# Expert stage of a graph and mixture-of-experts kernel: 128-token blocks against pairs of blocks with f16 halves

### Which function is being tuned?

```python
def reference(x, src, dst, edge_weight, weight, b, router_w, w1, b1, w2, b2):
    h = layernorm(x) @ weight                                   # 3125 x 256
    x = x + segment_sum(edge_weight[:, None] * h[dst], src, 3125) + b
    tokens = layernorm(x)
    probs = softmax(tokens @ router_w.T)                        # 8 experts
    rw, re = top_k(probs, 2)
    rw = rw / maximum(rw.sum(-1, keepdims=True), 1e-12)
    combine = zeros(3125, 8).at[rows, re].set(rw)
    out = tokens
    for e in range(8):
        out = out + combine[:, e:e+1] * (gelu(tokens @ w1[e] + b1[e]) @ w2[e] + b2[e])
    return x + out
```

### What was edited?

The unit of norm, routing and experts becomes a pair of blocks, 256 tokens; aggregation stays by block of 128, two blocks in the 8 slots of one turn, four slots each. There are 13 pairs, the last with 53 tokens. An expert's up runs 3 slots, its down 4 and its addition 5 slots behind the start of the pair's turn (`UP, DOWN, ADD`), so that experts run across turns. Up's matmuls have 256 moving columns. The gelu output is scaled and rounded to f16 on ScalarE (`hp` high half), VectorE makes the low half, and down is three f16 products with `w2` split into halves, which is done once ahead of the block stage in the place of `w1s`. The scales for that come from sums taken by ScalarE, with a chain of small VectorE operations (`bounds`, `scales`) between the sort's batches. The bias matmul becomes two f16 products of 512 columns for a pair. `weigh` writes both selection matrices of a group of chunks in one operation, and the last group has 2 chunks in place of 4. The diff, cut to its core (removed lines of the turns are those of the kernel above):

```diff
+        w2p = w1s[:, :, :].rearrange("p a n -> p (a n)").bitcast(f16).rearrange("p (s e c n) -> p s e c n", s=2, e=NE, c=KC)
...
-        x2T = wide[:, 3, :, :].rearrange("p a (c n) -> p a c n", c=KC)
-        hT = wide[:, 4, :, :].rearrange("p a (c n) -> p a c n", c=KC)
-        x2p = wide[:, 5, :, :].bitcast(f16).rearrange("p a (r c n) -> p a r c n", r=2, c=KC)
-        sm = sb("sm", [P, 2, 64])
+        x2T = wide[:, 2, :, :].rearrange("p a d -> p (a d)").rearrange("p (c n) -> p c n", c=KC)
+        acc = wide[:, 3:5, :, :]
+        x2p = xt[:, 0:4, :].rearrange("p a d -> p (a d)").bitcast(f16).rearrange("p (a r c n) -> p a r c n", a=2, r=2, c=KC)
+        hp = xt[:, 4:8, :].rearrange("p a d -> p (a d)").bitcast(f16).rearrange("p (a r c n) -> p a r c n", a=2, r=2, c=KC)
+        hT = xt[:, 8:12, :].rearrange("p a d -> p (a d)").rearrange("p (a c n) -> p a c n", a=2, c=KC)
...
+            with eng.Fori(0, 4) as i:
+                turn(i * 2 + 2, 0, True, True, True)
+                turn(i * 2 + 3, 1, True, True, True)
+            for t in range(10, NT):
+                turn(t, t % 2, True, True, True)
+            turn(NT, NT % 2, False, True, True)
+            turn(NT + 1, (NT + 1) % 2, False, False, True)
+
+
+        UP, DOWN, ADD = 3, 4, 5
...
+        def hidden_at(s, lag, t):
+
+
+            return (t - 1, s - lag, 1) if s >= lag else (t - 2, s + NE - lag, 0)
...
+            dve.wait_ge(s_b2hi, 4)
+            for g in range(2):
+                rows = slice(32 * g, 32 * g + NE)
+                v.scalar_tensor_tensor(b2p[rows, 1, g, :], b2s[rows, :], fac[rows, 7:8], b2p[rows, 0, g, :], ALU.mult, ALU.subtract)\
+                 .then_inc(s_b2lo, 1)
+            dve.wait_ge(s_hi2, 1)
+            for e in range(NE):
+                v.tensor_tensor(w2p[:, 1, e, :, :], w2s[:, e * KC:(e + 1) * KC, :], w2p[:, 0, e, :, :], ALU.subtract).then_inc(s_split2, 1)
...
+            def weigh(b, q, g):
+
+                n = columns(b, g)
+                if n > 0:
+                    dve.wait_ge(s_eq, SG * b + g + 1)
+                    w = recd[:, q, 1:3, g * J:g * J + n][:, :, None, :].to_broadcast([P, 2, P, n])
+                    v.tensor_tensor(S[:, q, :, g, :, 0:n], equal[:, g, None, :, 0:n].to_broadcast([P, 2, P, n]), w, ALU.mult).then_inc(s_S, 1)
...
+            def low_hidden(t, e):
+
+                n = width(t)
+                dve.wait_ge(s_hhi, NE * t + e + 1)
+                v.scalar_tensor_tensor(hp[:, e % 2, 1, :, 0:n], hT[:, e % 2, :, 0:n], fac[:, 5:6], hp[:, e % 2, 0, :, 0:n],
+                                       ALU.mult, ALU.subtract).then_inc(s_hl, 1)
...
+            def add_expert(t, q, e):
 
                 if e == 0:
-                    dve.wait_ge(s_comb, b + 1)
-                dve.wait_ge(s_y, NE * b + e + 1)
-                wait(dve, s_yacc, (NE + 1) * b + added(e))
-                n = tokens(b)
-                v.scalar_tensor_tensor(acc[0:n, q, :], py[e % 2][0:n, 0:D], sm[0:n, q, 56 + e:57 + e], acc[0:n, q, :],
-                                       ALU.mult, ALU.add).then_inc(s_yacc, 1)
+                    dve.wait_ge(s_comb, t + 1)
+                    dve.wait_ge(s_res, t + 1)
+                dve.wait_ge(s_y, NE * t + e + 1)
+                wait(dve, s_yacc, (NE + 1) * t + added(e))
+                n = BL if last_pair(t) else P
+                for a in blocks(t):
+                    ins = v.scalar_tensor_tensor(acc[0:n, q, a, :], py[e % 2][0:n, a * D:(a + 1) * D], comb[0:n, q, 32 * a + e:32 * a + e + 1],
+                                                 acc[0:n, q, a, :], ALU.mult, ALU.add)
+                ins.then_inc(s_yacc, 1)
...
+                for s in range(NE):
+                    now[0] = s
+                    if s == 0 and ahead:
+                        take_apart(t * 2 + 1, 1)
+                    if s == 4 and ahead:
+                        take_apart(t * 2 + 2, 0)
+                    if s == 0 and mid and not last_pair(t - 1):
+                        take_sum(t * 2 - 1, 1, t - 1)
+                    if s == 4 and agg:
+                        take_sum(t * 2, 0, t)
+                    select_next()
+                    u, e, old = hidden_at(s, DOWN, t)
+                    if mid if old else exp:
+                        low_hidden(u, e)
+                    if s == 3 and ahead:
+                        rest_of_hot(t * 2 + 1, 1)
+                    if s == 7 and ahead:
+                        rest_of_hot(t * 2 + 2, 0)
+                    if mid and s == 0:
+                        statistics(t - 1)
+                    if mid and s == 3:
+                        top_logit(t - 1)
+                        residual(t - 1, 1 - q)
+                    if mid and s == 4:
+                        probabilities(t - 1)
+                    if mid and s == 6:
+                        low_weights(t - 1)
+                    u, e, old = hidden_at(s, ADD, t)
+                    if mid if old else exp:
+                        add_expert(u, q if not old else 1 - q, e)
+                    if mid and s == 7:
+                        add_bias(t - 1, 1 - q)
+                    if mid and s == 0:
+                        newton(1)
+                    if mid and s == 1:
+                        newton(2)
+                        apply_norm(t - 1)
+                    if mid and s == 2:
+                        low_tokens(t - 1, 1 - q)
+                    if mid and s == 4:
+                        combine(t - 1, 1 - q)
+                    while now[1] < len(todo) and todo[now[1]][0] <= s:
+                        select_next()
+            turns(dve, turn)
...
+                if n == NS - 4:
+                    act.wait_ge(s_scaled, 1)
+                    act.wait_ge(s_where, 1)
+                    a.copy(w1p[:, 0, :, :, :].rearrange("p e c n -> p (e c) n"), w1s[:, :, :]).then_inc(s_hi, 1)
             cells_out(NS - 1, (NS - 1) % 2)
-            act.wait_ge(s_scaled, 1)
-            act.wait_ge(s_where, 1)
-            a.copy(w1p[:, 0, :, :, :].rearrange("p e c n -> p (e c) n"), w1s[:, :, :]).then_inc(s_hi, 1)
+            act.wait_ge(s_fac2, 1)
+            act.wait_ge(s_sums2, 4)
+            a.mul(w2s[:, :, :], w2s[:, :, :], fac[:, 6:7]).then_inc(s_scaled2, 1)
+            for g in range(4):
+                rows = slice(32 * g, 32 * g + NE)
+                a.mul(b2p[rows, 0, g % 2, :], b2s[rows, :], fac[rows, 7:8]).then_inc(s_b2hi, 1)
+            act.wait_ge(s_split, NE)
+            act.wait_ge(s_scaled2, 1)
+            a.copy(w2p[:, 0, :, :, :].rearrange("p e c n -> p (e c) n"), w2s[:, :, :]).then_inc(s_hi2, 1)
 
...
+            def hidden(t, e):
+
+                n = width(t)
+                act.wait_ge(s_h1, NE * t + e + 1)
+                wait(act, s_hl, NE * t + e - 1)
                 for m in range(KC):
+                    ins = a.activation(hT[:, e % 2, m, 0:n], ph[e % 2][:, m * 2 * P:m * 2 * P + n], ACT.Gelu,
                                        bias=b1T[:, e * KC + m:e * KC + m + 1], scale=fac[:, 3:4])
                 ins.then_inc(s_gelu, 1)
+                act.wait_ge(s_gelu, NE * t + e + 1)
+                wait(act, s_y, NE * t + e - 1)
+                a.mul(hp[:, e % 2, 0, :, 0:n], hT[:, e % 2, :, 0:n], fac[:, 5:6]).then_inc(s_hhi, 1)
+
+            def turn(t, q, agg, mid, exp):
+                ahead = agg and not last_pair(t)
+                for s in range(NE):
+                    if mid and s == 2:
+                        copy_tokens(t - 1, 1 - q)
+                    if mid and s == 3:
+                        copy_logits(t - 1)
+                    if ahead and s == 2:
+                        round_hot(t * 2 + 1, 1)
+                    if ahead and s == 6:
+                        round_hot(t * 2 + 2, 0)
+                    if mid and s == 5:
+                        copy_weights(t - 1)
+                    u, e, old = hidden_at(s, UP, t)
+                    if mid if old else exp:
+                        hidden(u, e)
+                    if mid and s == 3:
+                        exponentials(t - 1)
             turns(act, turn)
...
-            def up(b, q, e):
+            def transpose_weights(t, q):
+                pe.wait_ge(s_comb, t + 1)
+                pe.wait_ge(s_x2Tc, t * 2 + 2)
+                t_.transpose(ptr[:, 0:P], comb[:, q, :], ident[:, :]).then_inc(s_cT, 1)
+
+            def bias(t):
+                pe.wait_ge(s_cTlo, t + 1)
+                for r in range(2):
+                    ins = t_.matmul(ptr[:, 0:2 * D], lhsT=combT[:, :], rhs=b2p[:, r, :, :].rearrange("p a d -> p (a d)"), start=(r == 0), stop=(r == 1))
+                ins.then_inc(s_yb, 1)
+
+            def up(t, q, e):
                 if e == 0:
-                    pe.wait_ge(s_x2lo, b + 1)
-                wait(pe, s_gelu, NE * b + e - 1)
+                    pe.wait_ge(s_x2lo, t + 1)
+                    if isinstance(t, int) and t == 0:
+                        pe.wait_ge(s_split, NE)
```

(74 more changed lines are left out.)

### Where does the old version spend its time?

How to read it: one execution, slowest core, us unless ns; L and a number is a source line. 1 busy time by engine, 2 the same in 40 slices (tenths; PEclk the granted TensorE clock), 3 DMA queues, 4 the chain that set the end, 5 groups by cost and what they waited for, 6 DMA issues and landing times.

```text
span 718.3 us, 17139 instructions
## 1 busy us (share of the span) xinstructions
PE 615.7 (86%) x5484; PEld 506.7 (71%) x5484; DVE 538.0 (75%) x1789; ACT 326.5 (45%) x821; POOL 441.9 (62%) x465
## 2 busy tenths in 40 slices
PE   2669558755067999999999999999999999999996
PEld 1321436644035888888898888888888888888873
DVE  8999987873645778877777777887777777788563
ACT  1582234433002444555555554455455555444563
POOL 6450088787577777776767666666666766676000
PEclk9765688997566999999999999999999999999999
DMA  9800011110133333333333333333333333333000
GB/s 259 268 1 0 3 45 42 51 42 29 28 103 104 105 113 113 112 111 96 111 103 103 88 103 96 103 96 103 103 96 103 103 99 92 92 108 104 9 9 12
DMA packets 45981, 62.15 MB, mean 87 GB/s; under 512 B 19939, under 2 KB 34872, under 8 KB 45944
## 3 DMA queue, kind: packets, MB, share of 16 engines
q0 software_dynamic: 18352, 46.26, 21.9%
q1 hardware_dynamic: 25778, 15.22, 7.5%
q10 hardware_dynamic: 1814, 0.20, 0.2%
HBM read 53.77 MB, written 7.89 MB: 86 GB/s over the span
## 4 chain that ended last, share of the span: by engine, by line
PE 69%; POOL 14%; DVE 8%; issue 5%; DMA 2%; ACT 1%; POOLq 0%; SPq 0%
PE py L1287 25%; PE ph L1278 18%; PE pagg L1213 15%; POOL rec_scratch L557 11%; DVE posf L749 3%; PE pagg L1225 3%; PE pmisc L1267 2%; POOL stage L582 2%; PE pmisc L1125 1%; PE pmisc L1258 1%; PE pagg L1233 1%; DMA stage<-h_scratch,gidx 1%; PE ptr L1251 1%; ACT wide L1096 1%; DVE w1p L722 1%
## 5 line engine op out<-in xcount | busy, mean ns | idle before, releaser
L582 POOL DMA_INDIRECT stage<-h_scratch,gidx x342 | 333.4, 975 | 142.4 <-issue 96.9
L1096 ACT ACTIVATE wide<-ph,b1T,fac 128x128 f32<-128x128 f32 (+1 forms) x400 | 157.9, 452 | 225.7 <-PE ph L1278 216.5
L1287 PE MATMUL py<-w2s,wide 128*128 128x256 f32 (+1 forms) x800 | 211.2, 387 | 3.5 <-ACT wide L1096 3.5
L1278 PEld LDWEIGHTS ph<-wide,w1p 128*128 128x128 f16 x2400 | 148.5, 98 | 30.2 <-ACT wide L1096 1.6
L1278 PE MATMUL ph<-wide,w1p 128*128 128x128 f16 (+1 forms) x2400 | 164.4, 218 | 0.0
L1213 PE MATMUL pagg<-stage 128*128 128x256 f16 x1026 | 152.4, 281 | 10.5 <-DMA stage<-h_scratch,gidx 9.7
L950 DVE SCALAR_TENSOR_TENSOR wide<-py,sm,wide 128x256 f32<-128x256 f32 (+1 forms) x200 | 96.0, 480 | 76.6 <-PE py L1287 75.1
L1287 PEld LDWEIGHTS py<-w2s,wide 128*128 128x128 f32 (+1 forms) x800 | 134.2, 188 | 20.2 <-ACT wide L1096 4.2
L1213 PEld LDWEIGHTS pagg<-stage 128*128 128x128 f16 x1026 | 106.8, 115 | 20.4 <-issue 11.7
L557 POOL DMA_INDIRECT rec_scratch<-cellrow,placeof x56 | 79.3, 1416 | 61.5 <-ACT cellrow L1027 44.8
L864 DVE TENSOR_TENSOR stage<-stage,recd 128x512 f16<-128x512 f16 x250 | 98.6, 420 | 2.4
(11 more groups left out here) (233 smaller groups left out, 709.9 us busy)
## 6 DMA issues: line engine op xcount, KB each, us to landing
stage<-h_scratch,gidx POOLq DMA_INDIRECT x342
xt<-in_x SPq DMA_DIRECT2D x1, 3072.0 KB
h_scratch<-hs SPq DMA_DIRECT2D x24, 128.0 KB, 1.7
out<-wide SPq DMA_DIRECT2D x24, 128.0 KB
w1s<-in_L_ffn_w SPq DMA_DIRECT2D x1, 2048.0 KB, 12.1
w2s<-in_L_ffn_w SPq DMA_DIRECT2D x1, 2048.0 KB, 11.5
rec_scratch<-w1p POOLq DMA_DIRECT2D x1, 929.0 KB, 9.1
rec_scratch<-cellrow,placeof POOLq DMA_INDIRECT x56
```

The source lines that it names most:

```text
L582: pool.indirect_dma_start(G[:, c, :, :].rearrange("p s d -> p (s d)"), None, h_dram[:, :], bass.IndirectOffsetOnAxis(ap=gidx[:, q, c:c + 1 ...
L1096: ins = a.activation(hT[:, e % 2, m, 0:tokens(b)], ph[e % 2][:, m * P:m * P + tokens(b)], ACT.Gelu, bias=b1T[:, e * KC + m:e * KC + m + 1] ...
L1278: ins = t.matmul(ph[e % 2][:, m * P:m * P + tokens(b)], lhsT=w1p[:, w, e, c, m * P:(m + 1) * P], rhs=x2p[:, q, r, c, 0:tokens(b)], start=( ...
L1287: ins = t.matmul(py[e % 2][0:tokens(b), 0:D], lhsT=hT[:, e % 2, m, 0:tokens(b)], rhs=w2s[:, e * KC + m, :], start=(m == 0), stop=(m == KC ...
```

### What were the times without the change?

| | |
|---|---|
| median of 3 runs | 723.38 us (721.66 to 725.61) |
| the profiled execution | 720.11 us, span 718.3 us |
| TensorE matmuls (PE) | 615.7 us busy, 86% |
| TensorE weight loads (PEld) | 506.7 us, 71% |
| VectorE (DVE) | 538.0 us, 75% |
| ScalarE (ACT) | 326.5 us, 45% |
| GpSimd (POOL) | 441.9 us, 62% |

### What happened to the run time?

Run time went up by 10.3%.

The changed kernel took 798.13 us (796.77 to 799.42, 4 runs) against 723.5 us of the kernel before in the same series; the ratio is 1.103, with a 95% interval of 1.0995 to 1.1066. Its span is 796.8 us.

What follows compares the result with a forecast made beforehand. TensorE was taken to bound the kernel from about 230 to 655 us, with GpSimd's gathers a second floor. 723 - 33 (24 blocks) - 5 (end) + 4 (weight split) = 689 us, 8 times in 10 between 672 and 712.

Steps and rivals of the forecast that it cites:

- TensorE's work per block: TensorE in the block stage: 19.9 us per block before, about 17.9 us after the change.
- down in f16 saves and up does not: Expert matmuls on TensorE, per block: down from 8.5 to 6.8 us, saving 1.7; up from 6.7 to about 6.8.
- the coupling: Block stage: two engines at 17.8 us and VectorE in a strict order between them, expected 18.5 us per block.
- about 15 us of load per block: VectorE: gains about 1 and some 2 us per block, pays 2.7 for the low half, stays near 15.
- The rival that was named: Up, gelu, scaled copy, low half, down misses two TensorE steps; a microsecond's wait per slot, about 730 us; slower: 0.08.
- GpSimd's floor: Gathers on GpSimd: 14 per block at 0.97 us plus 0.29 of issue, 17.7 us per block, untouched by the change.
- the 24 blocks: Block stage: at 18.5 us per block, 24 blocks save 33 us.
- The second weight split: Splitting the second weights, partly ahead of the first gather: costs about 4 us.
- 5 us of gain: The end, after the last gather: should win some 5 us.

### Why was the prediction wrong?

**The forecast and the cause.** The forecast was 689 us, from the sum of each engine's work; measured were 798.1, against 723 before. The main cause is that TensorE idled for VectorE, above all at three fixed places per pair. In 320 us it waited 20.3 us for the routing weights, 13.6 for the normed tokens, 11.9 for the low half of the weights and 7.7 for the low half of the hidden values: 7.6 us per pair, with matmuls at the lower clock behind some of these waits. With the same work, and the first three requests placed later together with ScalarE's and VectorE's steps between them, the kernel took 738.2 us, so their place alone was worth 60 of the 75 us.

**TensorE's work per block.** The forecast was 17.9 us, 35.8 per pair, from the rate of the f16 matmuls with 256 columns. That held: with the hand-overs later and the low half left out TensorE is busy 306.8 us of 320 at 36.9 us per pair, so 35.4 us of work per pair. That down in f16 saves and up does not was right as well: by the starts of TensorE's steps, an expert's down took 0.87 us for a block before and 1.31 for two blocks after, its up 0.67 and 1.31.

**The step that failed: the coupling.** Forecast for VectorE was about 15 us of load per block. The changed kernel shows 218.9 us in 320, or 15.6 per block. The size was right and the conclusion from it wrong: a load of 68% does not say whether a result comes in time. The forecast took the fuller two engines at 17.8 us per block and put 0.7 us on VectorE's strict order between them, 18.5 in all; measured were 22.9 us per block, against the 19.0 that TensorE is busy there. So the term for the coupling was mis-sized: TensorE idles 3.8 us per block for VectorE, and the lower clock behind the waits adds some 1.3.

**Why the hand-overs come late.** What VectorE makes in its slot was due at the head of TensorE's next slot, and VectorE came too late for it in three ways.

- The routing weights, the longest wait. At one place an expert's up had ended at 435.6 us, the weights were there at 443.9, and TensorE had come to its request at 441.0: a chain of 8.3 us against 5.4. By the timeline 2.1 us of it go to ScalarE's gelu (1.02) and scaled copy (0.72), 2.0 to its table load (1.28) and the exponentials, and 4.2 to VectorE's routing chain, with a selection and an addition between its small steps. The low half of the hidden values is not on this chain: with it left out the wait stood at 2.8 us a pair.
- The normed tokens, 7.5 us against 5.4 (up's end at 418.4, the tokens at 425.9, the request at 423.8). Here VectorE was simply busy, for 12.8 of the 14 us up to the hand-over. The wait fell from 13.6 us in 320 to 7.8 with the low half left out, and stood at 14.4 when VectorE kept an operation of the same size in its place.
- The low half of the weights, for the bias. It stands right behind the low half of the hidden values, which can't begin before the scaled copy; VectorE waited 71.5 us in 320 for that copy. With that wait gone and VectorE's load kept, the bias's wait fell from 11.9 to 1.0 us.

Every engine here goes through its slots in a fixed order; the Trainium skill, "PSUM — Partial Sum Buffer", section "Engine vs sequencer instructions", calls the queues of ScalarE and VectorE strict FIFO and says that matmuls complete in program order. The trace agrees: the 12 aggregation matmuls behind the transpose need nothing of it, and started only behind it, with no wait of their own.

**The rival that was named.** The prediction named as the strongest way to the slower side that the chain up, gelu, copy, low half, down misses its slot, a microsecond in every slot, 730 us, and gave 8% to anything slower. The kind of mechanism was right, an engine late in its slot. The place was not: down waited only 7.7 us in 320, and 45.8 us stood at the routing and norm results. With the low half left out altogether the kernel took 735.2 us; with VectorE's load kept and only the waits around the low half gone it took 758.0. So 40 of these 63 us come from those waits, and 23 from the load, by one measurement each. The effects overlap: the later hand-overs are worth 60 us with the low half in place and 29 without it.

**The clock.** Nothing in the forecast had a price for it. Before, the granted clock was 1.00 from 320 to 680 us; in the changed kernel 0.93. Three microseconds of waiting, with the clock at 1.00 before them, were followed by three at 0.52, and twelve matmuls took 2.77 us instead of 1.47. TensorE's busy time per pair is 38.1 us where the kernel with hardly any waits, at a clock of 0.98, has 35.4: some 2.7 us per pair, in addition to the 7.6 of idling. Behind a wait of 2.09 us for the tokens nine matmuls of 256 columns took 1.92 us, 213 ns each; nine behind the shorter wait for the bias, at a clock of 1.00, took 0.98, 109 ns each. The Trainium skill, "TensorE: Matmul & The Clock Gate", section "What's actually happening", names two states, 1.2 GHz after idling and 2.4 GHz when busy. The trace agrees with two such levels: 213 ns is twice 109 within 3%.

**GpSimd's floor and the 24 blocks.** Forecast was 17.7 us per block from 0.97 us per gather and 0.29 of issue. In the fastest kernel tried, with the three hand-overs later and the low half left out, a gather takes 1.02 us and the pace is 18.4 us per block, as good as the 18.5 forecast. Even so the gain is 16 us (706.2 against 722.4), not 34. From the first gather to the last it saves 19.0 us (450.6 against 469.6), not 33. The forecast gave 24 blocks the full gain, but GpSimd had waited for TensorE for only 39.9 us in the whole of that stretch before, and 3.4 of them fell on the first 100 gathers, up to 320 us: seven blocks ran at GpSimd's own pace already. The fastest kernel cut the 39.9 us to 12.8, and its 342 gathers take 347.6 us in place of 333.4.

**Start and end.** The second weight split was put at 4 us; the first gather begins 2.7 us later. At the end 5 us of gain were forecast; the changed kernel needs 16.2 us more behind the last gather. The fastest kernel needs 56.6 us there, as before, so the 5 us are not there either. With down back in fp32 and the early requests kept, the end still took 70.3 us, so it is not long for the f16 chain alone. How much each wait costs there was not measured.

**What stays open.** No kernel that keeps the low half got below 738.2 us: with the three hand-overs later, down's wait for the low half rose from 7.7 to 29.6 us in 320. Whether a low half at the very head of VectorE's slot, or down a slot later, would reach 706 with it was not tried.

### What carries over to other kernels?

Busy shares say what an engine can't go below, not what pace a ring of in-order engines reaches. For every result that one engine makes in a slot and another asks for at the head of the next, add up the chain from what releases the first one's slot, through every engine that it crosses, and compare it with the time until the request; here that was 7.5 to 8.3 us against 5.4. When a change puts a new wait near the head of an engine's slot, what this engine hands over behind it in the slot can be late by it. Asking a slot later brought 60 us here, though another hand-over then waited longer. And a gain per block counts only for the blocks in which the engine that gets faster was the one waited for.

### What was not expected of the hardware?

Single waits of TensorE were followed by a lower granted clock: with a wait of 2.93 us it went from 1.00 before to 0.52 in the three microseconds after and 1.00 again behind those. Behind the wait of 1.73 us for the bias it stayed at 1.00. And the same gather instruction takes longer in the kernels with pairs and down in f16, 1015 to 1065 ns on average from 320 to 640 us against 973 before, while its median stays at 946 to 949 ns; single ones take up to 2.8 us. What draws these out was not tested; with down in fp32 and no scaled copy or low half it was 971 ns.
